# A macaron block's start: packed weight inputs, factor work on another engine, a new order of steps

## What was changed

The host lays w_fc and u out so that a partition's part is one piece, puts gate beside u, the turned fast_b beside v, and the four biases and w2 in one row; thirteen input tensors become eight. v now goes out on ScalarE's queue ahead of w_fc's second half, w_proj on SyncE's. "factors" moves from VectorE to GpSimd, where eight copies of a half of U become four; the constants of "masks" and low_rows are made by VectorE ahead of all steps. All three tables have new times.

```diff
-            "fc0": (fc_in[:, 0:HT // 2, :], w_fc[0:half, :].rearrange("(t p) d -> p t d", p=P)),
-            "u": (u_in[:, :, :], u.rearrange("(t p) r -> p t r", p=P)),
-            "v": (v_in[:, :], v),
-            "fast_b": (fbT_in[:, :], fast_b.rearrange("a b -> b a")),
-            "gate": (gateb[:, :], gate.partition_broadcast(P)),
-            "b1": (b1b[:, :], b1.partition_broadcast(P)),
...
+            "fc0": (flat(fc_in[:, 0:HT // 2, :]), w_fc[:, 0:HT * D // 2]),
+            "u": (ug_in[:, :], u_gate),
+            "v": (bv_in[:, :], fast_bT_v),
+            "rows": (rows_in[:, :], rows.partition_broadcast(P)),
...
-            fetch(sp, ("fc0", "u", "v", "fast_b", "gate", "W1", "b1", "w2", "bc", "b2"))
+            fetch(sp, ("fc0", "u", "proj", "W1", "rows"))
...
-            fetch(act, ("fc1", "proj"))
+            fetch(act, ("v", "fc1"))
...
+                    elif s.name == "factors" and s.number == 0:        # GpSimd
+                        pool.wait_ge(vf_ready, 1)
...
+                    elif s.name == "factors":                          # GpSimd
+                        t0, t1 = (s.number - 1) * HT // 2, s.number * HT // 2
+                        pool.wait_ge(loaded["u"], 16)
+                        pool.wait_ge(scales_done, s.number)
+                        then(nc.gpsimd.tensor_tensor(us[:, t0:t1, :], u_in[:, t0:t1, :], ...))
+                        then(nc.gpsimd.tensor_copy(uh[:, t0:t1, :], us[:, t0:t1, :]))
+                        then(nc.gpsimd.tensor_tensor(ul[:, t0:t1, :], us[:, t0:t1, :], ...))
+                        for q, part_of_u in enumerate((uh, ul, uh, uh)):
+                            last = nc.gpsimd.tensor_copy(rows_of[:, :, :, q, :], ...)
+                        last.then_inc(u_ready, 1)
...
-                        nc.vector.reciprocal(fc_inv[:, t0:t1], fc_scale[:, t0:t1])
+                        nc.vector.reciprocal(fc_inv[:, t0:t1], fc_scale[:, t0:t1]).then_inc(scales_done, 1)
```

More of the change, by code:

```diff
@@ L1 @@
 from contextlib import ExitStack
+import numpy as np
 import concourse.bass as bass
@@ L42 @@
     "first": {
[L43 to L66, removed]
-        0.4: [("weights", "A", 0, 9)],
[L68 to L86, removed]
[50 rows of a table added]
@@ L87 @@
         20.4: [("norm", "B", 0, 1)],
-        20.7: [("z", "A", 1, 1)],
-        21.7: [("norm", "A", 2, 0)],
[2 rows of a table added]
         23.4: [("turn", "B", 0, 1)],
[L91 to L115, removed]
[24 rows of a table added]
     },
     "full": {
[L118 to L121, removed]
+        -20.3: [("load", "A", 3, 0)],
+        -3.6: [("stats", "B", 1, 0)],
+        -1.6: [("norm", "B", 1, 0)],
@@ L122 @@
+        -0.3: [("stats", "A", 2, 1)],
         0.1: [("turn", "B", 1, 0)],
-        0.7: [("norm", "A", 2, 1)],
-        3.7: [("stats", "B", 1, 1)],
+        1.1: [("load", "A", 3, 1)],
+        1.4: [("norm", "A", 2, 1)],
+        4.1: [("stats", "B", 1, 1)],
         4.4: [("turn", "A", 2, 1)],
         4.7: [("hidden", "B", 1, 0, 1), ("hidden", "B", 1, 0, 0)],
-        5.4: [("norm", "B", 1, 1), ("score", "B", 1, 0)],
-        5.7: [("z", "A", 2, 1)],
+        5.1: [("norm", "B", 1, 1)],
+        5.4: [("score", "B", 1, 0)],
@@ L129 @@
+        6.1: [("z", "A", 2, 1)],
         7.4: [("turn", "B", 1, 1)],
[L130 to L142, removed]
-        19.7: [("norm", "A", 3, 0)],
[L144 to L148, removed]
+        8.4: [("stats", "D", 0, 0)],
+        8.7: [("hidden", "B", 1, 1, 1), ("hidden", "B", 1, 1, 0)],
+        9.1: [("norm", "D", 0, 0)],
@@ new lines @@
+        9.4: [("score", "B", 1, 1)],
+        10.1: [("peak", "B", 1, 0)],
+        12.4: [("turn", "D", 0, 0), ("crest", "B", 1, 0)],
+        13.4: [("exp", "C", 1, 0)],
+        13.7: [("mix", "C", 1, 0), ("mix", "C", 1, 1)],
+        14.1: [("mix", "C", 1, 2)],
+        14.4: [("z", "D", 0, 0)],
+        16.1: [("stats", "D", 0, 1)],
+        16.7: [("norm", "D", 0, 1)],
+        17.4: [("mix", "C", 1, 3)],
+        17.7: [("stats", "A", 3, 0)],
+        18.7: [("mix", "C", 1, 4), ("turn", "D", 0, 1)],
@@ L149 @@
+        19.7: [("norm", "A", 3, 0)],
+        22.1: [("z", "D", 0, 1)],
+        24.4: [("turn", "A", 3, 0), ("mix", "C", 1, 5), ("mix", "C", 1, 6), ("mix", "C", 1, 7)],
         26.4: [("total", "C", 1, 0)],
-        26.7: [("spread", "C", 1, 0)],
-        27.1: [("base", "C", 1, 0), ("pool", "C", 1, 0)],
+        26.7: [("spread", "C", 1, 0), ("base", "C", 1, 0)],
         27.4: [("base", "C", 1, 1)],
-        28.1: [("pool", "C", 1, 1)],
-        29.1: [("gate", "C", 1, 0)],
-        30.1: [("z", "A", 3, 0)],
@@ L156 @@
[L156 to L160, removed]
+        28.1: [("pool", "C", 1, 0)],
+        28.4: [("pool", "C", 1, 1)],
+        29.1: [("z", "A", 3, 0)],
+        29.7: [("gate", "C", 1, 0)],
+        32.1: [("base", "C", 1, 2)],
+        36.1: [("gate", "C", 1, 1)],
+        39.7: [("base", "C", 1, 3)],
+        40.1: [("pool", "C", 1, 2)],
         45.7: [("pool", "C", 1, 3)],
-        47.4: [("gate", "C", 1, 3)],
+        46.1: [("gate", "C", 1, 2)],
@@ L163 @@
+        47.1: [("gate", "C", 1, 3)],
     },
     "last": {
[26 rows of a table removed]
[25 rows of a table added]
         18.7: [("mix", "C", 1, 4), ("mix", "C", 1, 5)],
[1 row of a table removed]
[2 rows of a table added]
         20.4: [("mix", "C", 1, 6), ("mix", "C", 1, 7)],
[28 rows of a table removed]
[23 rows of a table added]
         35.1: [("pool", "C", 2, 0)],
         35.4: [("turn", "D", 1, 1)],
[3 rows of a table removed]
[6 rows of a table added]
         40.1: [("pool", "C", 2, 2), ("norm", "D", 2, 0)],
[2 rows of a table removed]
[1 row of a table added]
         44.1: [("pool", "C", 2, 3)],
[6 rows of a table removed]
[5 rows of a table added]
         54.4: [("z", "D", 2, 1)],
@@ L364, in all_steps, with macaron @@
     return out
-def macaron(nc, x, W1, b1, w2, b2, Wc, bc, fast_b, w_fc, w_proj, u, v, gate, out):
+def macaron(nc, x, W1, Wc, w_fc, w_proj, u_gate, fast_bT_v, rows, out):
     ctx = ExitStack()
@@ L385, in macaron @@
         proj_row = sb("proj_row", [P, 2, D])
-        b1b = sb("b1b", [P, D])
-        w2b = sb("w2b", [P, D])
-        bcb = sb("bcb", [P, D])
-        b2b = sb("b2b", [P, 1])
-        gateb = sb("gateb", [P, 1])
+        rows_in = sb("rows_in", [P, 3 * D + 1])
+        b1b, w2b, bcb = [rows_in[:, n * D:(n + 1) * D] for n in range(3)]
+        b2b = rows_in[:, 3 * D:3 * D + 1]
         ident = sb("ident", [P, P])
@@ L400, in macaron @@
         proj_in = sb("proj_in", [P, KT, H])
-        u_in = sb("u_in", [P, HT, R])
-        v_in = sb("v_in", [R, D])
-        fbT_in = sb("fbT_in", [R, R])
+        ug_in = sb("ug_in", [P, HT * R + 1])
+        u_in, gateb = ug_in[:, 0:HT * R].rearrange("p (t r) -> p t r", r=R), ug_in[:, HT * R:HT * R + 1]
+        bv_in = sb("bv_in", [R, R + D])
+        fbT_in, v_in = bv_in[:, 0:R], bv_in[:, R:R + D]
         fc_sum = sb("fc_sum", [P, HT])
@@ L474, in macaron @@
         loaded = {name: sem(f"loaded_{name}") for name in (
-            "fc0", "fc1", "u", "v", "fast_b", "gate", "proj", "W1", "Wc", "b1", "w2", "bc", "b2")}
+            "fc0", "fc1", "u", "v", "proj", "W1", "Wc", "rows")}
         memset_done, const_done, vector_chain, scalar_chain = (
@@ L478, in macaron @@
         sums_done, below_done, signs_done = sem("sums_done"), sem("below_done"), sem("signs_done")
+        scales_done, pool_chain = sem("scales_done"), sem("pool_chain")
         fc_summed, fc_signed = sem("fc_summed"), sem("fc_signed")
@@ L562, in claim @@
                     wait(pe, offset_done, use.batch + 1)
-        half = HT // 2 * P
         WEIGHTS = {
-            "fc0": (fc_in[:, 0:HT // 2, :], w_fc[0:half, :].rearrange("(t p) d -> p t d", p=P)),
-            "fc1": (fc_in[:, HT // 2:HT, :], w_fc[half:H, :].rearrange("(t p) d -> p t d", p=P)),
+            "fc0": (flat(fc_in[:, 0:HT // 2, :]), w_fc[:, 0:HT * D // 2]),
+            "fc1": (flat(fc_in[:, HT // 2:HT, :]), w_fc[:, HT * D // 2:HT * D]),
             "proj": (proj_in[:, :, :], w_proj.rearrange("(t p) h -> p t h", p=P)),
-            "u": (u_in[:, :, :], u.rearrange("(t p) r -> p t r", p=P)),
-            "v": (v_in[:, :], v),
-            "fast_b": (fbT_in[:, :], fast_b.rearrange("a b -> b a")),
-            "gate": (gateb[:, :], gate.partition_broadcast(P)),
+            "u": (ug_in[:, :], u_gate),
+            "v": (bv_in[:, :], fast_bT_v),
             "W1": (W1_in[:, :, :], W1.rearrange("(t p) d -> p t d", p=P)),
             "Wc": (Wc_in, Wc.rearrange("(t p) d -> p t d", p=P)),
-            "b1": (b1b[:, :], b1.partition_broadcast(P)),
-            "w2": (w2b[:, :], w2.rearrange("a d -> (a d)").partition_broadcast(P)),
-            "bc": (bcb[:, :], bc.partition_broadcast(P)),
-            "b2": (b2b[:, :], b2.partition_broadcast(P)),
+            "rows": (rows_in[:, :], rows.partition_broadcast(P)),
         }
@@ L625, in _, with then @@
```

(106 more changed lines are left out.)

## The computation

```python
def ffn(x):                                   # twice, with the same weights
    h = bitlinear(x, w_fc) + gate * (x @ v.T @ fast_b.T @ u.T)
    r = maximum(h, 0)
    return bitlinear(r * r, w_proj)
# bitlinear: scale = clip(mean|w|, 1e-5) of each row, w -> clip(round(w / scale), -1, 1) * scale
def attn(x):
    h = tanh(x @ W1.T + b1); s = h @ w2.T + b2
    e = exp(s - max(s)); ctx = cumsum(e * x) / cumsum(e)
    return tanh(concat(ctx, x) @ Wc.T + bc)
x = x + 0.5 * ffn(layernorm(x))               # x: 8 x 1024 x 256
x = x + attn(layernorm(x))
x = x + 0.5 * ffn(layernorm(x))
```

## The kernel as it stood

| | before |
|---|---|
| time, median of 3 (lowest to highest) | 790.53 us (790.46 to 790.67) |
| profiled execution's own time | 791.13 us |
| its span | 789.4 us |
| TensorE (PE) busy | 761.5 us, 96% |
| VectorE (DVE) busy | 650.9 us, 82% |
| ScalarE (ACT) busy | 578.0 us, 73% |
| GpSimd (POOL) busy | 70.1 us, 9% |
| granted TensorE clock, mean | 0.998 |
| PE idle in front of L1071, of it behind the copy to proj_row | 1.4 us, 1.3 us |
| PE busy between 60 and 750 us (690 us) | 681.5 us |
| first half of w_fc landed | 7.33 us |

### Its profile

The page is one execution under the profiler, slowest core; times in us unless marked ns, Lnnn a source line. Parts: engine busy times, 40 slices in busy tenths (PEclk is TensorE's granted clock), DMA queues, the critical chain, the costliest instruction groups (busy, mean ns, idle before and its releaser), DMA issues.

```text
span 789.4 us, 13780 instructions
## 1 busy us (share of the span) xinstructions
PE 761.5 (96%) x4730; PEld 645.3 (82%) x4730; DVE 650.9 (82%) x1668; ACT 578.0 (73%) x1025; POOL 70.1 (9%) x105
## 2 busy tenths in 40 slices
PE   3999999999999999999999999999999999999997
PEld 3788887888888878888888887898888887887886
DVE  5768897988699869988699886998878898989755
ACT  5798766767678677875777766876768875757985
POOL 1001100101010000101010010110101110000000
PEclk9999999999999999999999999999999999999999
DMA  8003000000210001100011000100000000000001
GB/s 250 28 1 134 1 2 1 1 1 1 55 54 1 1 2 53 55 1 0 2 54 54 1 1 12 51 20 2 1 27 28 1 1 1 12 17 28 27 27 54
DMA packets 10918, 21.02 MB, mean 27 GB/s; under 512 B 2512, under 2 KB 4192, under 8 KB 10848
## 3 DMA queue, kind: packets, MB, share of 16 engines
q1 hardware_dynamic: 9904, 18.04, 6.9%
q10 hardware_dynamic: 944, 2.10, 0.8%
HBM read 11.75 MB, written 8.39 MB: 26 GB/s over the span
## 4 chain that ended last, share of the span: by engine, by line
PE 82%; DVE 10%; ACT 5%; issue 2%; DMA 1%; DVEq 0%; ACTq 0%
PE bank L1071 28%; PE bank L1091 26%; PE bank L1125 11%; PE bank L1048 5%; PE bank L1080 5%; PE bank L1110 4%; PE bank L1059 3%; ACT r L699 2%; DVE r2l L897 2%; DVE xn L878 2%; DVE ffn L905 1%; DVE bn L864 1%; DMA fc_in<-in_L_ffn_w_fc_dram 1%; DVE hid L926 1%; DVE xl L885 1%
## 5 line engine op out<-in xcount | busy, mean ns | idle before, releaser
L1091 PE MATMUL bank<-projT,r2h 128*128 128x256 f32 x1024 | 254.1, 287 | 0.3 <-DVE r2l L897 0.3
L1091 PE MATMUL bank<-projT,r2l 128*128 128x256 f32 x1024 | 247.0, 279 | 0.0
L897 DVE TENSOR_TENSOR r2l<-r,r2h 128x512 fp32r<-128x512 f32 x256 | 174.8, 688 | 63.1 <-ACT r L709 62.4
L699 ACT ACTIVATE r<-bank,fc_scale 128x512 f32<-128x512 f32 x256 | 156.1, 688 | 96.1 <-PE bank L1080 94.0
L1091 PEld LDWEIGHTS bank<-projT,r2h 128*128 128x128 f32 x1024 | 192.5, 188 | 18.2 <-issue 13.1
L1071 PE MATMUL bank<-xh,fcT 128*128 128x512 f32 x512 | 203.6, 398 | 1.4 <-ACT proj_row L683 1.3
L1071 PE MATMUL bank<-xl,fcT 128*128 128x512 f32 x512 | 202.5, 396 | 0.0
L1091 PEld LDWEIGHTS bank<-projT,r2l 128*128 128x128 f32 x1024 | 192.6, 188 | 2.6
L709 ACT ACTIVATE r<-r 128x512 f32<-128x512 f32 x256 | 162.0, 633 | 8.1
L706 ACT ACTIVATE r2h<-r 128x512 fp32r<-128x512 f32 x256 | 160.3, 626 | 0.0
L1071 PEld LDWEIGHTS bank<-xh,fcT 128*128 128x128 f32 x512 | 96.2, 188 | 22.5 <-ACT proj_row L683 1.7
(11 more groups left out here) (119 smaller groups left out, 951.6 us busy)
## 6 DMA issues: line engine op xcount, KB each, us to landing
out_dram<-X SPq DMA_DIRECT2D x32, 256.0 KB, 2.2
X<-in_L_attn_x_dram SPq DMA_DIRECT2D x15, 512.0 KB, 5.5
proj_in<-in_L_ffn_w_proj_dram ACTq DMA_DIRECT2D x1, 1024.0 KB, 10.6
X<-in_L_attn_x_dram ACTq DMA_DIRECT2D x1, 512.0 KB, 5.4
fc_in<-in_L_ffn_w_fc_dram SPq DMA_DIRECT2D x1, 512.0 KB, 6.5
fc_in<-in_L_ffn_w_fc_dram ACTq DMA_DIRECT2D x1, 512.0 KB, 7.8
X<-in_L_attn_Wc_dram SPq DMA_DIRECT2D x1, 512.0 KB, 4.9
X<-in_L_attn_W_dram SPq DMA_DIRECT2D x1, 256.0 KB, 8.8
```

Source lines behind the costliest of these rows:

```text
L699: nc.scalar.activation(r[t % QUAD][:, :], work[s.bank][:, :], ACT.Relu, scale=fc_scale[:, s.j:s.j + 1]).then_inc(relu_done, 1)
L897: nc.vector.tensor_tensor(r2l[t % R2][:, :], r[t % QUAD][:, :], r2h[t % R2][:, :].bitcast(F32), ALU.subtract).then_inc(r2l_done, 1)
L1091: last = nc.tensor.matmul(acc[c // 2][:, (c % 2) * D:(c % 2 + 1) * D], half[t % R2][:, c * P:(c + 1) * P], projT[:, s.j, :], start=(s.j == ...
```

## On the chip

Change in run time: -1.3%.

| | before | after |
|---|---|---|
| time, median | 790.58 us | 780.17 us |
| lowest to highest | 790.46 to 790.67 | 780.10 to 780.58 |
| ratio (95% interval) | | 0.9869 (0.9855 to 0.9884) |
| span of the profiled execution | 789.4 us | 778.4 us |
| PE / DVE / ACT / POOL busy | 761.5 / 650.9 / 578.0 / 70.1 us | 758.5 / 646.7 / 577.5 / 75.8 us |

The changed kernel is 10.4 us faster; 784.5 to 789.5 had been forecast. The profiled execution of before took 791.13 us, 0.6 above its median, and received the first half of w_fc late: ScalarE began on it at 7.35 us, and at 6.88 to 7.16 us in the traces of four other kernels with the old start, whose first up product came at 25.11 to 25.34 us. So the first up product of the changed kernel, at 23.78 us, is 1.3 to 1.8 us earlier.

A forecast was written before the change was run, and what follows sets the result against it. The prediction took TensorE as 96% busy, with idle time lying before the first up product, whose start VectorE sets. Sum: 790.5 - 2.8 (first up product) - 0.8 (second quad's wait) = 786.9 us, range 784.5 to 789.5.

The forecast's parts named there:

- I take their reordering as zero, give or take 1.5 us: Steady stages, 60 to 750 us: only 8.5 us of TensorE idle, so their new order was priced at zero, ±1.5 us.
- First up product 2.8 us earlier by VectorE's sequence: Start of kernel: with VectorE's work reordered and U and V removed, first up product near 23.0 instead of 25.77 us.
- The 1.5 us put behind it as an estimate: Start: two transposed blocks and their copies between the first split's end at 21.5 us and the first up product.
- A start gained stays gained: Whole kernel: the 2.8 us gained at the first up product was subtracted in full from the 790.5 us total.
- A shorter wait in front of the second quad, 0.8 us: The 1.3 us wait for the copy to proj_row shrinks, as 0.98 us of token copies move behind it: 0.8 us.
- 3.6 forecast for the whole start: Start of kernel: the 2.8 us at the first up product and the 0.8 us at the second quad.
- GpSimd does the U and V work in time: Start: twenty operations of 342 ns, 7 us from 9.5 us on, are in time if none is much longer.
- Larger pieces bring the first weights some tenths earlier: Start, weight loads: larger transfer pieces may bring the first weights some tenths earlier; no separate term in the sum.

## Looking back

### Why the prediction was wrong

The main cause of the 10.4 us is the new order of steps from the first up product on, not the faster start. The kernel before, with its own start, loads and VectorE work, but with all three tables new from time 0 on, took 781.48 us: 9.3 us less. With the two later tables alone it took 785.27 us, 5.4 us less; the new first table from 0 on adds 3.9 us to that. The start adds the last 1.1 to 1.3 us, and alone it gives nothing (791.96 us). The order works by the waits it takes away: behind the first up product TensorE waited 9.8 us in all before, 5.6 with the later tables new, 2.5 with all three, and 2.6 in the changed kernel.

Here a quad is the up products of four hidden tiles, a turn the eight transposes of a half of the tokens, yl the low half of the attention's running total, and a group's landing the addition of its feed-forward result to the tokens.

Step by step:

- **"I take their reordering as zero, give or take 1.5 us": this is the step that failed.** The forecast had the size in hand: TensorE had no work for 8.5 us between 60 and 750 us, beside a busy share of over 98%. It was a few named waits: six of 0.54 and one of 0.55 us for a relu, three of up to 0.98 us for yl, two in front of turns (1.05 and 0.52). The new order removes nearly all; 1.3 us of idle time are left. A batch became 0.85 us shorter (93.73 us to 92.88), though it held only 0.59 us of idle; TensorE's busy time in it fell by 0.26 us too, and why is not shown. With the relu wait removed by two moves alone, a batch was 0.35 to 0.60 us shorter, so the 0.85 is not the price of that wait alone.
- **First up product 2.8 us earlier by VectorE's sequence:** it came 1.3 to 1.8 us earlier (at 23.78 us, against 25.61 in the trace of before and 25.11 to 25.34 in four others with the old start). The sum put the z correction right behind the low half of the turned tokens on VectorE. Between them lie TensorE's products with V (18.89 to 20.14 us) and ScalarE's copy of z, so VectorE idled 1.46 us, and the first split of w_proj, behind whose blocks the up products stand in order, ended near 22.9 us instead of 21.5. The 1.5 us put behind it as an estimate, for which no row was given, were 0.9. Nor did VectorE alone set the old start: in the chain of before TensorE and ScalarE hold the time from 18.50 us on, ScalarE's copies that of 22.00 to 24.08.
- **A start gained stays gained:** this was assumed, and is false by itself. With the new start and the old order behind it the time was 791.96 us. TensorE waited 2.50 us behind its first quad for tokens of the second half, and its clock fell. The new start had itself moved their load, from 9.18 to 19.11 us, behind the load of Wc, which waits for the signs, and two loads of the next batch. With this one turn moved behind the weight blocks the time was 789.62 us, 1.2 us less than before.
- **A shorter wait in front of the second quad, 0.8 us:** the wait for proj_row is gone, and a new one of 1.10 us for the second half's norm stands near it. At the second group's landing the two traces are 3.2 us apart (77.67 and 74.44 us), against 3.6 forecast for the whole start, but only 1.2 us of this are the start's. 0.4 us are the late w_fc in the trace of before (the kernel with only the later tables new lands at 77.22), and 1.6 come with the new order (75.64 with the old start and all tables new).
- **GpSimd does the U and V work in time:** right. Its operations took 0.2 to 0.6 us, V was ready at 14.3 us and U's second half at 17.5. In the new order the move matters: with this work back on VectorE the kernel took 785.27 us, 5.1 more, and 3.7 more in the one execution whose clock stayed full. The Trainium skill, GPSIMD Engine Reference, section "Engine selection", puts two-input elementwise work on GpSimd at about half of VectorE's speed and one-input work near VectorE's rate. The trace agrees roughly: the scaling of u, two inputs, took 0.60 and 0.45 us where VectorE took 0.22, but its low half, two inputs as well, 0.32 against 0.23; the cast, one input, took 0.31 and 0.24 us against 0.20.
- **Larger pieces bring the first weights some tenths earlier:** not borne out. ScalarE began on them at 6.94 us after and 7.35 before, but at 6.88 to 7.16 us in four other traces with the old layout and at 6.89 to 7.05 in five others with the new one.

The parts do not add up as the forecast's sum took them to: start alone +1.3 us, later tables alone -5.4, both together -4.7, all three -10.4. With start and first table new but the later tables old the kernel took 791.53 us. The two orders clash where they overlap: steps of the old tables then stood ahead of the total that TensorE waits for (1.71 us), and further waits of 1.53 and 1.47 us followed.

What inside the tables does it is shown only in part. Two entries of the table "full", the turn and one attention product put behind the up quad, gave 1.8 us (788.90 us), with the relu waits gone from the full batches. The turn alone gave nothing (791.38 us): the wait moved some 5 us further on, to the product of the total. The Trainium skill, Perfetto Trace Analysis, section "Matmuls", advises to rotate independent groups through PSUM banks so that the reading of one overlaps the next. This kernel rotates four banks and waited all the same: the attention product claimed its bank 0.54 us before ScalarE had read it, and with a turn in between, which needs none of the four, it did not wait. Which of the remaining moves give the other 3.6 us of the later tables stays open. Of the 3.9 us of the first table the traces show 3.1 us as idle time gone, above all the waits for proj_row (1.24), in front of a turn (1.05) and for yl (0.98, now 0.18); which of its moves does what was not tested.

### What to carry to other kernels

Where the bounding engine is 96% busy, list its waits by line and count, and price a reordering by their sum rather than at zero: 9.8 us stood behind the first up product here, and the new order alone gave 9.3. The sum is an estimate and no strict limit, as the batch with 0.59 us of idle that became 0.85 us shorter shows. Put a step that needs no shared buffer between a quad and the next claim of its buffers, and then look for where the wait went, since moving one step alone can only shift it. A lead won at the start is kept only if the steps right behind it have their data; look up what the first wait behind it is released by. Before a difference of some tenths between two traces is explained, look at a second trace with the same start.

### What was not expected of the hardware

- With the new start and the old order behind it, TensorE's granted clock fell to its lower level (0.51 of full speed, about 1.2 GHz, from 32 to 35 us) after a wait of 2.50 us at 28 to 31 us. With the later tables new as well it waited 2.67 us at the same place, and the clock read 1.00 in that stretch. A pause of this length is therefore a risk here, not a fixed price: the executions of the first of these kernels spread from 790.4 us (mean clock 0.999) to 793.4 us (0.996), where those of before spread over 0.34 us.
- With the U and V work back on VectorE, TensorE waited 1.89 us and then 0.56 us, and the granted clock was 0.67 from 25 to 30 us; the eight transposes of that stretch took 1.97 us, where they take 1.09 at the upper level. Its four executions took 783.89 us at a mean clock of 1.000 to 786.79 us at 0.994.
